# Decay layer: neighbour counts taken by VectorE in earlier passes and decoded later

**Profiler page.** How to read it: one execution, slowest core, us unless ns; L and a number is a source line. 1 busy time by engine, 2 the same in 40 slices (tenths; PEclk the granted TensorE clock), 3 DMA queues, 4 the chain that set the end, 5 groups by cost and what they waited for, 6 DMA issues and landing times.

```text
span 803.1 us, 10684 instructions
## 1 busy us (share of the span) xinstructions
PE 710.6 (88%) x3856; PEld 306.4 (38%) x3856; DVE 418.3 (52%) x959; ACT 290.9 (36%) x430; POOL 148.0 (18%) x130
## 2 busy tenths in 40 slices
PE   5598699999999999999899998897489999998870
PEld 5233244444444444444443444343332323232230
DVE  0000000000033333655687778886777888889866
ACT  0100000000101013333477776774345555555361
POOL 0000000000000000000000000000058788877640
PEclk9989799999999999999999999998599999999895
DMA  8999971995099607980005658000003585464001
GB/s 321 428 426 424 427 309 31 398 428 250 17 405 430 255 1 300 428 378 0 1 1 227 284 225 371 1 1 5 1 1 114 227 341 232 182 266 170 2 1 45
DMA packets 17907, 167.78 MB, mean 209 GB/s; under 512 B 4794, under 2 KB 5243, under 8 KB 5499
## 3 DMA queue, kind: packets, MB, share of 16 engines
q1 hardware_dynamic: 17852, 167.06, 50.7%
HBM read 166.20 MB, written 0.85 MB: 208 GB/s over the span
## 4 chain that ended last, share of the span: by engine, by line
PE 75%; DVE 13%; DMA 5%; issue 3%; ACT 1%; POOL 1%; DVEq 0%; SPq 0%; POOLq 0%
PE banks L489 34%; PE banks L666 9%; PE banks L708 5%; DMA slots<-a_blocks 5%; PE banks L598 4%; PE banks L709 4%; DVE work L1099 4%; PE banks L617 3%; PE banks L600 3%; PE banks L499 2%; PE banks L625 2%; PE banks L472 1%; DVE slots L1367 1%; PE banks L740 1%; POOL slots L460 1%
## 5 line engine op out<-in xcount | busy, mean ns | idle before, releaser
L489 PE MATMUL banks<-slots,work 128*64 128x384 f32 (+1 forms) x1664 | 308.3, 524 | 19.8 <-issue 10.8
L460 POOL TENSOR_TENSOR slots<-slots 128x512 f32<-128x512 f32 (+1 forms) x126 | 147.8, 1203 | 628.6 <-DVE slots L1367 628.4
L489 PEld LDWEIGHTS banks<-slots,work 128*64 128x64 f32 x1664 | 116.9, 139 | 183.3 <-issue 169.0
L829 ACT ACTIVATE work<-banks,cols 128x384 uint16<-128x384 f32 x208 | 116.6, 606 | 41.9 <-PE banks L600 39.8
L900 ACT ACTIVATE slots<-banks,cols 128x1024 f32<-128x1024 f32 (+1 forms) x91 | 95.5, 1052 | 88.7 <-PE banks L709 76.0
L1099 DVE SCALAR_TENSOR_TENSOR work<-slots,work 128x768 bf16<-128x768 f32 (+1 forms) x100 | 102.4, 1024 | 28.3 <-PE banks L600 23.1
L799 ACT COPY work<-banks 128x384 f32<-128x384 f32 (+1 forms) x32 | 16.2, 505 | 220.3 <-PE banks L489 220.3
L666 PE MATMUL banks<-slots,work 128*64 128x512 f32 (+1 forms) x364 | 93.3, 593 | 1.4 <-POOL slots L460 1.4
L598 PE MATMUL banks<-work,tri_sb 128*128 128x384 bf16 x208 | 70.9, 342 | 6.7 <-DVE work L1099 6.0
L1367 DVE SCALAR_TENSOR_TENSOR slots<-slots,banks 128x1024 f32<-128x1024 f32 (+1 forms) x63 | 71.3, 1139 | 6.3 <-ACT slots L900 5.5
L617 PE MATMUL banks<-work 128*128 128x384 bf16 x208 | 69.2, 339 | 5.6 <-DVE work L1151 5.0
(11 more groups left out here) (171 smaller groups left out, 535.1 us busy)
## 6 DMA issues: line engine op xcount, KB each, us to landing
slots<-a_blocks SPq DMA_DIRECT2D x78, 1664.0 KB, 18.7
slots<-a_blocks SPq DMA_DIRECT2D x4, 6656.0 KB, 19.6
slots<-a_blocks SPq DMA_DIRECT2D x1, 3328.0 KB, 10.7
slots<-xt SPq DMA_DIRECT2D x1, 845.0 KB
work<-x_nat SPq DMA_DIRECT2D x1, 832.0 KB, 8.6
out<-work SPq DMA_DIRECT2D x1, 768.0 KB
cst<-consts SPq DMA_DIRECT2D x1, 451.0 KB, 15.3
work<-early SPq DMA_DIRECT2D x1, 192.0 KB, 7.0
```

What stands on the lines that cost most here:

```text
L460: pool.tensor_tensor(s, s, a6(t % 2, 2 * h + u, cnt), ALU.mult).then_inc(mul_p, 1)
L489: last = pe.matmul(banks[side * D:(side + 1) * D, c % 2, 0:cnt * P], operand[:, order[at], :], a_slot[:, s0:s0 + cnt, order[at], :], start ...
L829: act.activation(wt[side][g % WEIGHT_RING].bitcast(U16)[:, 0:w], banks[:, 4 + (2 * g + side) % COUNT_RING, 0:w], ACT.Relu, bias=cols[:, 11 ...
```

**Old kernel.**

- time, median of 3 (range): 806.12 us (805.37 to 806.85)
- profiled execution: 804.96 us
- its span: 803.1 us
- TensorE matmul, busy: 710.6 us (88%)
- VectorE, busy: 418.3 us (52%)
- ScalarE, busy: 290.9 us (36%)
- GpSimd, busy: 148.0 us (18%)
- DMA: 167.78 MB, mean 209 GB/s

**Computes.**

```python
def _L0_gnn_ref(x, L, weights, bias):
    T_prev, T_curr = x, L @ x
    out = x @ weights[0] + T_curr @ weights[1]
    for k in range(2, 4):
        T_next = 2.0 * (L @ T_curr) - T_prev
        out = out + T_next @ weights[k]
        T_prev, T_curr = T_curr, T_next
    return out + bias

def _L1_gnn_ref(X, t, Wt, B, W1, b1, W2, b2):
    h = tanh(concatenate([X, t], 1) @ W1 + b1)
    XB = X @ B.T
    return h @ W2 + b2 + Wt @ XB - sum(Wt, axis=1, keepdims=True) * XB

def _L2_gnn_ref(input, adj, weight, bias):      # the decay layer
    support = input @ weight
    mask = (adj != 0).astype(support.dtype)
    rank = cumsum(mask, axis=1)
    deg = rank[:, -1:]
    k = minimum(deg, 100.0)
    pos = rank - (deg - k)
    w = mask * where(pos > 0, 0.5 ** (k - pos), 0.0)
    return w @ support + bias

x = layernorm(x + L0(x, adj)); x = layernorm(x + L1(x, adj))
x = layernorm(x + L2(x, adj)); x = layernorm(x + L3(x, adj))
```

**Patch.** A node's index is now 26 times its partition plus its block, so that one partition holds 26 consecutive nodes. While pass 1's blocks are resident VectorE sums each chunk's (a != 0) over the 26 blocks, and one triangular matmul per chunk gives the count behind each partition's nodes (the base). During later passes VectorE adds the blocks one by one to this base (bytes), ScalarE cuts the counts at 100 and issues their stores to DRAM. In the decay layer the bytes are loaded back, a code is decoded into a power of two by ScalarE (9 of 13 columns of 128) and VectorE (4 of 13), and the weight is the difference of two neighbouring powers. The decay layer reads no adjacency, runs in two halves of 26 units instead of four parts of 26 steps, and its weights are 1664 wide. A chunk's slots are now reloaded only when VectorE has read them too. The order of the chunks, the output's layout in DRAM and the norms behind the decay layer (two of 13 blocks for 13, 6 and 7) change with it.

```diff
-CHUNKS = [(0, 3), (3, 4), (7, 3), (10, 3)]
+CHUNKS = [(10, 3), (3, 4), (7, 3), (0, 3)]
...
+JOBS = 2 * NC
+CODES = NB + 1
+FIRST_CODES = 14
+STAGES = 4
+WEIGHT_RING = 6
+FIRST_JOB = 11
+QUARTER = HB * P // 4
...
-NORMS5 = [(HB, HB), (7, 6), (0, 7)]
+NORMS5 = [(0, HB), (HB, HB)]
+OUT5 = [(0, 7), (7, 6)]
...
@@ sync
+            for c in range(NC):
+                sp.wait_ge(prod, c + 1)
+                sp.wait_ge(rs, NB * (c + 1))
+                load_rows(c, 0)
...
@@ tensor
+            def counts_after(n):
+
+                c = n % NC
+                pe.wait_ge(rs, NB * (n + 1))
+                pe.wait_ge(b8, n - 3) if n >= 4 else pe.wait_ge(xw_sb, len(XW_GROUPS))
+                w = CHUNKS[c][1] * P
+                pe.matmul(banks[:, 4 + n % 4, 0:w], tri_sb[:, 0, :], row_sums[n % 2][:, 0:w], start=True, stop=True)\
+                    .then_inc(after, 1)
...
-                last = pe.matmul(o, tri_sb[:, 0, :], suffix[g % MASK_RING][:, at:at + cnt * P], start=True, stop=(i == 0))
-                if i:
-                    last = pe.matmul(o, tri_sb[:, 1, :], suffix[(g - 1) % MASK_RING][:, at:at + cnt * P], start=False, stop=True)
-                last.then_inc(c_done, 1)
...
+                pe.wait_ge(w_rdy, half * NB + t)
+                for n, bank in enumerate(HALF_BANKS[half]):
+                    pe.matmul(banks[:, bank, 0:QUARTER], split_of(NB - t)[:, 0, 0:2 * D],
+                              wt[(half * CODES + t - 1) % WEIGHT_RING][:, n * QUARTER:(n + 1) * QUARTER], start=(t == 1), stop=False)
...
@@ scalar
+            def store_codes(n, part):
+
+                for pair in pairs_of(n)[part]:
+                    job, i = divmod(pair, PAIRS)
+                    w = CHUNKS[job % NC][1] * P
+                    act.wait_ge(v_rdy, 2 * pair + 2)
+                    if pair >= STAGES:
+                        act.wait_ge(st_done[pair % STAGES], 16 * (pair // STAGES))
+                    act.activation(stage[pair % STAGES][:, 0:2 * w], counts[pair % 2][:, 0:2 * w], ACT.Relu,
+                                   bias=cols[:, 3:4], scale=-1.0).then_inc(cv, 1)
+                    act.wait_ge(cv, pair + 1)
+                    act.dma_start(codes[job][:, (2 * i + 1) * w:(2 * i + 3) * w], stage[pair % STAGES][:, 0:2 * w])\
+                        .then_inc(st_done[pair % STAGES], 16)
...
-                act.activation(wt[side][g % WEIGHT_RING].bitcast(U16)[:, 0:w], banks[:, 4 + (2 * g + side) % COUNT_RING, 0:w],
-                               ACT.Relu, bias=cols[:, 11:12]).then_inc(w_rdy, 1)
+                act.activation(to[:, 0:9 * P].rearrange("p (c w) -> p c w", c=3), code_narrow[e][:, :, at, :], ACT.Relu,
+                               bias=cols[:, 11:12] if t else base_bias, scale=128.0 if t else -128.0).then_inc(fa, 1)
...
@@ vector
+                    if b == 0:
...
+                        dve.tensor_scalar(sums, a_slot[:, s0:s0 + cnt, b, :], 0.0, None, ALU.not_equal).then_inc(rs, 1)
+                    else:
+                        dve.wait_ge(rs, n * NB + b)
+                        dve.scalar_tensor_tensor(sums, a_slot[:, s0:s0 + cnt, b, :], 0.0, sums, ALU.not_equal, ALU.add).then_inc(rs, 1)
...
+                        dve.scalar_tensor_tensor(split(counts[pair % 2][:, u * w:(u + 1) * w], cnt),
+                                                 a_slot[:, s0:s0 + cnt, NB - 1 - (2 * i + u), :], 0.0, split(before, cnt),
+                                                 ALU.not_equal, ALU.add).then_inc(v_rdy, 1)
+
+            dve.wait_ge(xw_sb, len(XW_GROUPS))
+            for n in range(6 * NC + 1):
+                if n < 2 * NC:
+                    count_rows(n, range(0, 10))
+                count_codes(n, slice(0, 2))
+                if n:
+                    (back_1, back_2, back_3)[(n - 1) // (2 * NC)]((n - 1) % (2 * NC))
+                if 2 <= n < 2 * NC + 2:
+                    base_codes(n - 2)
+                if n < 2 * NC:
+                    count_rows(n, range(10, NB))
+                count_codes(n, slice(2, None))
...
+                dve.tensor_scalar(to[:, 9 * P:HB * P], code_wide[e][:, at, :], scale, offset, ALU.mult, ALU.add).then_inc(fv, 1)
...
+                w = wt[(u - 1) % WEIGHT_RING]
+                dve.tensor_tensor(w, w, wt[u % WEIGHT_RING], ALU.subtract).then_inc(w_rdy, 1)
```

More of the change, by code:

```diff
@@ L44 @@
 EPS = 1e-5
-CHUNKS = [(0, 3), (3, 4), (7, 3), (10, 3)]
+CHUNKS = [(10, 3), (3, 4), (7, 3), (0, 3)]
 NC = len(CHUNKS)
 PAIRS = NB // 2
[L50 to L55, removed]
+CUM = [sum(n for _, n in CHUNKS[:c + 1]) for c in range(NC)]
+SLOT_ORDER = [s for s0, cnt in CHUNKS for s in range(s0, s0 + cnt)]
+XT_SLOT = SLOT_ORDER[-1]
+NARROW = [c for c in range(NC) if CHUNKS[c][1] == 3]
+WIDE = 1
+BY_COLUMN = [s for c in NARROW + [WIDE] for s in range(CHUNKS[c][0], sum(CHUNKS[c]))]
 assert sum(c for _, c in CHUNKS) == HB and NB % 2 == 0
-assert sorted(COMM_SLOTS) == sorted(DECAY_SLOTS) == list(range(HB))
+assert sorted(SLOT_ORDER) == sorted(BY_COLUMN) == list(range(HB))
+assert len(NARROW) == 3 and CHUNKS[WIDE][1] == 4
 CUT = 100
[L62 to L65, removed]
+DECODE = float(128 * (127 - CUT))
+DECODE_BASE = float(128 * 127)
+UNSCALE = 2.0
+JOBS = 2 * NC
[5 more added lines that the diff above has]
+QUARTER = HB * P // 4
+HALF_BANKS = [(0, 2, 4, 5), (1, 3, 6, 7)]
 NEAR = 0.5
@@ L289, in gnn_kernel @@
         spl_rdy = sem("split_ready")
-        m_rdy = sem("suffix_masks_ready")
-        c_done = sem("counts_done")
+        rs = sem("row_sums_ready")
+        after = sem("counts_after_done")
+        b8 = sem("base_codes_ready")
+        b8_st = sem("base_codes_stored")
+        b8_ld = [sem(f"base_codes_loaded{c}") for c in range(NC)]
+        v_rdy = sem("codes_ready")
+        cv = sem("codes_cut")
+        st_done = [sem(f"stage_stored{n}") for n in range(STAGES)]
+        el = [sem(f"codes_loaded_{part}") for part in ("early", "late")]
+        fa = sem("decoded_by_act")
+        fv = sem("decoded_by_vector")
         w_rdy = sem("weights_ready")
-        w_used, c5 = ([sem(f"{name}_{side}") for side in "ab"] for name in ("weights_used", "decay_sum_in_sbuf"))
+        w_used = sem("weights_used")
+        c5 = sem("decay_sum_in_sbuf")
         o5 = sem("decay_out")
@@ L326, in gnn_kernel, with pairs_of, ring_free @@
         block = ctx.enter_context(nc.Block())
+        def pairs_of(n):
+            if not FIRST_JOB <= n <= FIRST_JOB + 2 * JOBS:
+                return []
+            job, part = divmod(min(n, 6 * NC + 2) - FIRST_JOB, 2)
+            first, last = job * PAIRS + 7 * part, job * PAIRS + (PAIRS if part else 7)
+            if job == JOBS - 1:
+                first, last = job * PAIRS + (0, 5, 9)[n - 6 * NC - 1], job * PAIRS + (5, 9, PAIRS)[n - 6 * NC - 1]
+            return list(range(first, last))
+        def ring_free(eng, u):
+            v = u - WEIGHT_RING
+            if v < 0:
+                if u == WEIGHT_RING - 1:
+                    eng.wait_ge(prod, 7 * NC + 3)
+                return
+            half, t = divmod(v, CODES)
+            if t < NB:
+                eng.wait_ge(w_used, half * PAIRS + t // 2 + 1)
+            else:
+                eng.wait_ge(w_rdy, (half + 1) * NB)
         @block.sync
@@ L359, in _ @@
[L359 to L365, removed]
+                    sp.dma_start(a_flat[:, s], a_blocks[h * HB + s]).then_inc(ld[s], 16)
+            for c in range(NC):
+                sp.wait_ge(prod, c + 1)
+                sp.wait_ge(rs, NB * (c + 1))
+                load_rows(c, 0)
@@ new lines, in _ @@
+            for c in range(NC):
+                sp.wait_ge(prod, 2 * NC + c + 1)
+                sp.wait_ge(rs, NB * (NC + c + 1))
+                load_rows(c, 1)
+            sp.wait_ge(b8_st, 16 * JOBS)
+            for c in range(NC):
+                sp.wait_ge(prod, 4 * NC + c + 1)
+                sp.wait_ge(v_rdy, NB * (c + 1))
+                load_rows(c, 0)
+                sp.dma_start(base_of(c), codes[NC + c][:, 0:CHUNKS[c][1] * P]).then_inc(b8_ld[c], 16)
+            for c in range(NC):
+                sp.wait_ge(prod, 6 * NC + c + 1)
+                sp.wait_ge(v_rdy, NB * (NC + c + 1))
+                load_rows(c, 1)
@@ new lines, in load_codes @@
+            def load_codes(half, e):
+                first, n = e * FIRST_CODES, code_n[e]
+                for c in range(NC):
+                    w = CHUNKS[c][1] * P
+                    src = codes[NC * (1 - half) + c][:, first * w:(first + n) * w]
+                    if c == WIDE:
+                        sp.dma_start(code_wide[e], src.rearrange("p (t w) -> p t w", w=w)).then_inc(el[e], 16)
+                    else:
+                        sp.dma_start(code_narrow[e][:, NARROW.index(c), :, :], src.rearrange("p (t w) -> p t w", w=w)).then_inc(el[e], 16)
@@ new lines, in _ @@
+            sp.wait_ge(prod, 7 * NC + 1)
+            for n in range(STAGES):
+                sp.wait_ge(st_done[n], 16 * len(range(n, JOBS * PAIRS, STAGES)))
```

(172 more changed lines are left out.)

358 lines of the change are left out of this document (158 added, 200 removed).

**Estimate beforehand.** It took TensorE to bound the product passes and decay stage before, and VectorE to pace the decay stage after. 806 us minus 58 plus 52, with a little rounded off, gave 798 us, range 770 to 835.

**Effect.** New time over old: 1.1074, so slower.

The changed kernel takes 892.93 us (median of 4 runs, 890.95 to 896.43), the kernel before 806.49 us in the same runs: 1.1074 times as long, with a 95% interval of 1.1029 to 1.1118. It is slower by 86 us.

What follows compares the result with a forecast made beforehand.

Steps and rivals of the forecast that it cites:

- The decay layer would save 55 to 60 us: Decay layer: counting matmuls leave TensorE, VectorE sets the pace; 54 units at 1.55 us plus 20, about 105 us for 160.
- The feared case: Decay layer: subtraction at one element a cycle, 2.45 us a unit, no gain, about 855 us; slower overall had chance 0.40.
- Row counts in the first pass: Pass 1: 208 VectorE operations of about 0.62 us, 130 us plus 11 of old work; pass 2's first product some 26 us late.
- Counting in the later passes: Later passes: about 8 us of VectorE per chunk beside 4.4 of normalisation; 2.7 us lost on eight chunks, about 4 next layer.
- The stores: the step that failed: Product passes: the prediction gave the stores of codes no cost in its sum.
- A little would come off the start of the ball layer and the stores: Start of the ball pass and the stores: a little rounded off, bringing the sum to about 798 us.
- The additive form of the sum: Whole kernel: 806 us minus 58 saved plus 52 lost, a little rounded off, about 798 us.
- five terms: Whole kernel: decay layer saving 58, pass 2 some 26 late, 2.7 on each of eight chunks, about 4 next layer, small rounding.

**Why the prediction was wrong.**

The forecast was 798 us, slightly faster than before, within 770 to 835. It is 892.93 us.

**Main cause.** Getting the codes ready during the product passes costs 88 us: with VectorE's counts, ScalarE's cuts and the stores all left out the kernel took 804.43 us. 49 of the 88 are the stores to DRAM (843.95 us with the stores alone left out), and 39.5 the counting and cutting. Another 29 us are the row sums of the first pass (863.87 us without them), and 27 the output's last store (865.52 us with it cut into 112 and 15 partitions). Against these 145 us the decay layer gives back 60.

- *The decay layer would save 55 to 60 us, with VectorE setting the pace at about 1.55 us a unit: right in the time, half right in the reason.* From the last product to the flag behind it the time fell from 172.2 to 112.4 us, by 59.8; both were forecast a little low (160 and 105), the difference was not. The subtraction of 1664 two-byte elements, for which no row had a price and which was assumed to take 1.0 us, took 1.02; the decoding of 512 codes took 0.42, put at 0.55 (the row it was scaled from, 1013 ns for 768 or 896 elements, gives 0.58 to 0.68). A unit took 1.62 us in the middle of the layer, but VectorE did not fill it: it was busy 23.64 of 30 us and TensorE 22.41, and each waited for the other, VectorE for the matmuls that free a weight buffer. That the unit came out so near 1.55 is in part luck: decoding put too high made up for a wait that was not foreseen. No run tried more buffers. The Trainium skill's page "VectorE: DVE Perf Modes" (section on the perf-mode tier table) gives a two-tensor operation on bf16 twice the f32 rate; the trace agrees, with 1017 ns for 1664 bf16 elements and 1.87 us for an f32 operation on as many. The feared case, one element a cycle, did not come.
- *Row counts in the first pass would make the second start some 26 us late: right, and slightly low.* 208 operations, put at 0.62 us, took 592 ns each plus their chaining; the second pass's first chunk came 29.5 us later, and leaving the sums out gave 29.1 us back.
- *Counting in the later passes would cost 22 us in pass 3 and 4 in layer 1: the first term right, the second mis-sized.* With the stores left out, passes 2 and 3 were 18.5 us longer than before, all of it in pass 3, where VectorE was busy 69.44 of 79 us and set the pace, as was reckoned (the step's own figures, 8 plus 4.4 less 10.15 us on each of eight chunks, make 18 and not 22). But layer 1 was 24.7 us longer without stores (340.65 to the last product's end at 466.21, 125.6 us for 100.9), and 3.0 us longer with counts and cuts gone too (322.78 to 426.68, 103.9 us): counting and cutting cost it 21.7 us, for 4. The step reckoned VectorE's busy time against TensorE's, engine by engine. What it missed is the order on ScalarE: the copy of the turned features, which TensorE needs for the hidden layer, stood behind cuts that had to wait for VectorE's counts, and these behind VectorE's normalisation of the chunk before, so that the engines waited in turn. TensorE's wait for that copy is 18.1 us with counts and 4.1 without.
- *The stores: the step that failed.* The sum gave them no term at all, and the prediction gave no reason for that. The bytes are few (11.5 MB of 182). But a store must have landed before ScalarE may reuse its buffer of four, and while slots are loaded a store of 96 KB lands every 4.22 us, as often as a slot of 1664 KB, where cuts that need not wait for a store follow each other in 1.4 to 1.6 us. ScalarE waited 48.4 us, and TensorE 50.0 us for the copies behind those cuts; with the stores left out 12.2 us of TensorE's wait remained. With the loads' rows cut to a quarter, and nothing else changed, ScalarE's wait fell to 14.4 us and the time to 859.09 us.
- *A little would come off the start of the ball layer and the stores: wrong for the output's store.* The output's new order puts 127 partitions into the large store in place of 128. That store ran at 27 GB/s for 217 before, and the end came 25.6 us later.

The additive form of the sum was sound: with counts, cuts and stores of codes and nearly all row sums left out and the output store cut in two, the kernel takes 750.62 us, 56.9 below the kernel before on the same chip (807.53). Three of its five terms (decay layer, first pass, third pass) were within 4 us; the range failed by the stores of codes (49 us), the output store (27 us) and the mis-sized layer 1 (18 us).

**What to carry to other kernels.**

When work moves from a bottleneck into earlier stages, list for each engine the whole order of its instructions there: a wait put in front of a copy that the bottleneck engine needs can cost as much as the wait (here 48.4 us of waiting for stores and 49 us of time), even on an engine that is busy 38% of the time. Be wary of small stores that something waits for beside loads with rows many times as long: shorter rows in the loads gave 33.8 us back here; more buffers for the stores were not tried. Look at the partition count of every transfer that a change of layout touches, the last store above all, since nothing hides it.

**What the runs showed of the hardware.**

**Stores with short rows beside loads with long rows.** During a burst of slot loads (402 GB/s between 203 and 219 us) stores of 128 rows of 768 bytes landed one per 4.22 us, the time of 128 load rows of 13,312 bytes (1.70 MB at 402 GB/s is 4.24 us), and the two queues moved 542 packets each; in the chain of waits a store lasted 16.64 us with four in flight. Rows of 3328 bytes in the loads brought that to 5.83 and 6.65 us. The Trainium skill's page "DMA: Bandwidth & Descriptors" (section on queues, rings and completion order) says that a DMA engine takes turns between queues packet by packet. The trace with the long rows agrees, with its 542 packets on either queue; how many rows make one turn was not settled, and with the quartered rows it was 1299 packets of loads to 929 of stores between 201 and 212 us.

**127 partitions.** The store of 127 rows of 6144 bytes ran at 27 GB/s, the same rows as a store of 112 and one of 15 at 248 to 413 GB/s in most of their slices. Behind the store of 127 rows the queue was also slow to issue: in the timeline of the kernel after, issuing two later output stores, small ones, took 12.90 and 18.65 us, for 0.93 us at most when the store was cut.

```profile
853.98 12.90 SPq L487 DMA_DIRECT2D out<-work  x1
...
867.40 18.65 SPq L490 DMA_DIRECT2D out<-work  x1
```

The same page of the Trainium skill (section on why a DMA increments its semaphore by 16) says that the number of engines of a transfer divides its outermost size, so that 127 partitions leave one. The trace agrees: 27 GB/s is about a sixteenth of the 427 GB/s of the best slices of the whole run, and the 16 DMA engines were busy 0.07 of these last 36 us.

**TensorE's clock fell with its waits.** Between 245 and 400 us of the kernel after TensorE was busy 114.59 of 155 us and its mean granted clock was 0.86, between the two levels of 0.5 (1.2 GHz) and 1.00 (2.4 GHz). With counts, cuts and stores left out it was busy 231.54 of 235 us between 165 and 400 us, at 1.00. One product behind a wait of 4.3 us took 10.83 us for 52 matmuls of 384 columns (mean granted clock 0.79 from 372.0 to 383.2 us), where 8.61 us is usual, so the waits cost a little more than their length.
